# Attention's q and k rows in 64-partition strips, one head each, with scores of two heads side by side and three banks for maxima

**Trace summary.** How to read it: one execution, slowest core, us unless ns; L and a number is a source line. 1 busy time by engine, 2 the same in 40 slices (tenths; PEclk the granted TensorE clock), 3 DMA queues, 4 the chain that set the end, 5 groups by cost and what they waited for, 6 DMA issues and landing times.

```text
span 227.2 us, 3094 instructions; the slowest of 8 cores (220.5 to 227.2 us)
## 1 busy us (share of the span) xinstructions
PE 195.0 (86%) x1152; PEld 129.7 (57%) x1152; DVE 146.5 (64%) x293; ACT 107.5 (47%) x167; POOL 45.0 (20%) x57
## 2 busy tenths in 40 slices
PE   0099799999792996999899999999999899999981
PEld 0098556676440423677555544343268799999950
DVE  0036789474659365558999758858146978788552
ACT  2038912203232103443289736758785764454362
POOL 6000000001059900002131670039800000000000
PEclk9999969999999699999999999999999999999997
DMA  6999999998789806758790000000000000000002
GB/s 116 274 323 346 327 331 331 330 317 239 222 276 330 375 3 234 325 197 226 206 157 5 2 0 4 2 0 1 4 0 0 3 0 0 4 0 4 0 0 92
DMA packets 8119, 31.84 MB, mean 140 GB/s; under 512 B 1140, under 2 KB 2332, under 8 KB 5544
## 3 DMA queue, kind: packets, MB, share of 16 engines
q1 hardware_dynamic: 7112, 30.26, 41.5%
q10 hardware_dynamic: 992, 1.38, 2.5%
HBM read 28.97 MB, written 2.62 MB: 139 GB/s over the span
## 4 chain that ended last, share of the span: by engine, by line
PE 59%; DVE 19%; ACT 9%; DMA 6%; SPq 4%; issue 2%; ACTq 0%; DVEq 0%
PE pair L962 19%; DVE mx L865 9%; PE pair L1175 7%; DMA up_raw<-in_up_wT 6%; PE gate_ps L962 4%; PE pair L1160 4%; PE val_ps L962 4%; PE pair L1165 4%; SPq L314 4%; PE gen_down_ps L999 3%; PE gen_up_ps L999 3%; DVE rows_hi L731 2%; PE y_ps L1049 2%; DVE xres L659 1%; ACT L449 1%
## 5 line engine op out<-in xcount | busy, mean ns | idle before, releaser
L865 DVE TENSOR_REDUCE mx<-pair 128x1 f32<-128x512 f32 x64 | 42.4, 689 | 10.6 <-PE pair L1160 10.4
L449 ACT ACTIVATE pbuf<-pair 128x1024 f32<-128x1024 f32 x32 | 32.4, 1026 | 18.6 <-PE pair L1170 9.5
L1160 PE MATMUL pair<-kpad,qring 128*128 128x512 f32 x64 | 28.4, 452 | 1.9 <-DVE mx L865 0.8
L1165 PE MATMUL pair<-qring,kpad 128*128 128x512 f32 x64 | 23.0, 411 | 0.8 <-ACT pbuf L449 0.8
L1160 PEld LDWEIGHTS pair<-kpad,qring 128*128 128x128 f32 x64 | 11.8, 187 | 19.5 <-DVE mx L865 16.2
L1175 PE MATMUL pair<-pbuf,vaug 128*32 128x512 f32 (+1 forms) x160 | 16.4, 515 | 0.0
L1165 PEld LDWEIGHTS pair<-qring,kpad 128*128 128x128 f32 x64 | 11.5, 188 | 6.4 <-ACT pbuf L449 2.8
L435 POOL TENSOR_TENSOR diag<-neg_ident,mx 128x512 fp32r<-128x512 f32 x6 | 6.6, 1102 | 41.1 <-DVE mx L865 32.3
L377 POOL TENSOR_TENSOR rows_lo<-xres,rows_hi 128x256 fp32r<-128x256 f32 x3 | 2.4, 805 | 59.6 <-DVE rows_hi L731 59.6
L449 ACT ACTIVATE qT<-qT_ps 128x1024 bf16<-128x1024 bf16 x4 | 4.1, 1024 | 20.4 <-PE qT_ps L1039 20.4
L449 ACT ACTIVATE p_hi<-pf 128x256 fp32r<-128x256 f32 x16 | 6.7, 418 | 12.2 <-DVE pf L659 12.2
(11 more groups left out here) (238 smaller groups left out, 495.2 us busy)
## 6 DMA issues: line engine op xcount, KB each, us to landing
chunk<-in_gen_w SPq DMA_DIRECT2D x16, 1024.0 KB, 15.0
up_raw<-in_up_wT SPq DMA_DIRECT2D x4, 512.0 KB, 12.8
down_raw<-in_down_wT SPq DMA_DIRECT2D x1, 1024.0 KB, 14.9
fgate_raw<-in_gate_wT SPq DMA_DIRECT2D x1, 1024.0 KB, 5.9
fhid_raw<-in_hid_wT SPq DMA_DIRECT2D x1, 1024.0 KB, 8.1
fout_raw<-in_out_wT SPq DMA_DIRECT2D x1, 1024.0 KB, 10.1
k_parts<-k_stage SPq DMA_DIRECT2D x2, 512.0 KB, 3.2
qring<-q_parts SPq DMA_DIRECT2D x3, 256.0 KB, 4.2
```

The source lines that it names most:

```text
L449: return nc.scalar.activation(out, in_, fn, **kw)
L865: v.tensor_reduce(mx[:, n:n + 1], mx_ps[:, qt % 2], AX, ALU.max).then_inc(S["mx"], 1)
L1160: mm(mx_ps[:, qt % 2], qring[:, hd // 2, qt * P:(qt + 1) * P], kpad[:, hd, :], start=True, stop=True) \
L1165: return mm(st_ps[kt // 2][:, kt % 2], kpad[:, hd, kt * P:(kt + 1) * P], qring[:, hd // 2, :], start=True, stop=hd >= EARLY)
```

**Old kernel.**

| what | value |
|---|---|
| time, median of 2 runs | 237.77 us (228.43 to 247.12) |
| the profiled execution's own time | 229.23 us |
| its span on the slowest core (core 2; the others 220.5 to 225.6) | 227.2 us |
| TensorE, busy share of the span | 86% (195.0 us) |
| VectorE | 64% (146.5 us) |
| ScalarE | 47% (107.5 us) |
| GpSimd | 20% (45.0 us) |
| granted TensorE clock, mean of the span on core 2 | 0.979 |
| 110 to 122 us: TensorE / VectorE / ScalarE busy | 11.47 / 11.70 / 9.36 us of 12 |
| 134 to 146 us: TensorE / VectorE / ScalarE busy | 11.55 / 9.15 / 7.71 us of 12 |
| 158 to 164 us: TensorE / VectorE / ScalarE busy | 6.00 / 0.17 / 4.72 us of 6 |

**Reference program.**

```python
def _attention(x, W_q, W_k, W_v, W_o):
    b, l, dm = x.shape                  # 8, 512, 256
    d_head = dm // N_HEADS              # 16 heads of 16
    scale = sqrt(N_HEADS / dm)
    def split(y):
        return y.reshape(b, l, N_HEADS, d_head).transpose(0, 2, 1, 3)
    q, k, v = split(x @ W_q.T), split(x @ W_k.T), split(x @ W_v.T)
    attn = jax.nn.softmax(scale * jnp.einsum('bnqd,bnkd->bnqk', q, k), axis=-1)
    o = jnp.einsum('bnqk,bnkd->bnqd', attn, v)
    return o.transpose(0, 2, 1, 3).reshape(b, l, dm) @ W_o.T
```

**Patch.** The 48 rows of one head now lie in a strip of 64 partitions: heads 2c and 2c+1 of pair c have rows 0 to 47 and 64 to 111 of one block, for q and for k alike, and row 48 of a strip carries the maximum. `kpad` with its zeroes is replaced by `kring` of half the size; a score product contracts over 48 or 49 partitions, starting at partition 0 or 64. The loop goes over pairs and key blocks: two score products, one for each head of the pair, write to the two halves of a PSUM pair, and one Exp covers both. The maxima use three banks in turn, and the turned maxima take their turn in the same banks. Pairs 0, 1 and 7 have their maximum taken off by the diagonal, pairs 2 to 6 by the row (before: heads 0 to 5 by the diagonal, pairs 3 to 7 by the row). `pbuf` has 8 slots instead of 6. The filling products before the loop (`keep_busy(7, ...)`) are gone, GpSimd builds the selection matrices earlier and takes over the normalising of the second group of heads, and the sync queue instead of ScalarE's issues the loads of q's rows (6 instead of 3).

```diff
@@ -36,16 +36,19 @@
 NC2 = NH // 2
 SLOTS = 3
 SLOT_PARTS = {"q": (0, 0, 1), "k": (0, 1, 0)}
-MAX_ROW = SLOTS * 2 * DH
+STRIP = 64
+MAX_ROW = SLOTS * DH
 SPREAD_PAIRS = 2
-EARLY = 6
-NSLOT = 6
-
-AHEAD = (3, 5, 6, 8, 9, 10, 11, 12, 13, 14, 15, 16, 16, 16, 16, 16)
-TURN = {4: 3, 6: 4, 8: 5, 10: 6, 12: 7}
-WEIGH = {(0, 1): 0, (1, 0): 1, (1, 1): 2, (2, 0): 3}
-EVAC = (7, 11, 15)
-SPREAD = (11, 15)
+ROW_PAIRS = (2, 3, 4, 5, 6)
+DIAG_PAIRS = (0, 1, 7)
+NSLOT = 8
+NMX = 3
+
+PACE = (20, 29, 38, 47, 56, 65, 69, 69)
+TURN = {(c - 1, 2): c for c in ROW_PAIRS}
+SPREAD = {9: 0, 13: 1}
+WEIGH = {(c, kt): (c // 2 - 1, kt) for c in (2, 4, 6) for kt in range(KT)}
+EVAC = {(2 * G + 3, 0): G for G in range(NG - 1)}
...
@@ -56,6 +59,14 @@
 
 (C_NORM, C_GA, C_BA, C_AA, C_GF, C_BF, C_AF, C_LIN) = range(8)
 (V_BD, V_BU, V_OB, V_W, V_B, V_LB) = range(6)
+
+MX_ITEMS = []
+for _hd in range(NH):
+    for _qt in range(KT):
+        MX_ITEMS.append((_hd, _qt))
+        if _hd % 2 == 0 and _hd // 2 - 1 in ROW_PAIRS and _qt == 1:
...
@@ -257,14 +268,17 @@
         l1d_ps = y_ps
         l1u_ps = [pair[0][:, k] for k in range(KD)]
         mean_ps = pair[1][:, 0]
-        qk_ps = {("q", 0): pair[1][:, 1], ("k", 0): pair[2][:, 0], ("q", 1): pair[2][:, 1], ("k", 1): pair[3][:, 0]}
+        qk_ps = {("q", 0): pair[1][:, 1], ("k", 0): pair[2][:, 0], ("q", 1): pair[2][:, 1], ("k", 1): pair[3][:, 1]}
         QK = [(n, m) for m in range(2) for n in "qk"]
-        rows_ps = [pair[1][:, 1], pair[2][:, 0], pair[2][:, 1]]
+        rows_ps = [[pair[1][:, 1], pair[2][:, 0]], [pair[1][:, 1], pair[2][:, 0]]]
         rnt_ps = pair[0][:, 0, 0:KT]
-        v_ps = [pair[3][:, 1], pair[1][:, 0]]
-        mx_ps = pair[0]
+        v_ps = [pair[3][:, 0], pair[1][:, 0]]
+        mx_ps = [pair[0][:, 0], pair[0][:, 1], pair[3][:, 1]]
         st_ps = pair[1:3]
-        turn_ps = pair[3][:, 1, 0:P]
+
+        def mx_bank(item):
+            return mx_ps[MX_ITEMS.index(item) % NMX]
+
         halves = [(hh, slice(hh * L // 2, (hh + 1) * L // 2)) for hh in range(2)]
         av_ps = pair[3][:, 0]
...
@@ -296,15 +310,13 @@
         def load_rows(queue, n, m):
 
             c0, c1 = (m * NC2 // 2, (m + 1) * NC2 // 2) if m else (SPREAD_PAIRS, NC2 // 2)
+            ring = qring if n == "q" else kring
             for slot, part in enumerate(SLOT_PARTS[n]):
-                rows = slice(2 * DH * slot, 2 * DH * (slot + 1))
-                heads = parts[n][:, part].rearrange("(c r) q -> r c q", r=2 * DH)[:, c0:c1]
-                if n == "q":
-                    queue.dma_start(qring[rows, c0:c1].bitcast(F32), heads).then_inc(S["ring1" if m else "q0_ring"], 16)
-                for s in range(2 * (n == "k")):
-                    one = slice(rows.start + DH * s, rows.start + DH * (s + 1))
-                    queue.dma_start(kpad[one, 2 * c0 + s:2 * c1:2].bitcast(F32), heads[DH * s:DH * (s + 1)]) \
-                        .then_inc(S["ring1" if m else "k0_ring"], 16)
+                heads = parts[n][:, part].rearrange("(c s r) q -> s r c q", s=2, r=DH)
+                for s in range(2):
+                    row = STRIP * s + DH * slot
+                    queue.dma_start(ring[row:row + DH, c0:c1].bitcast(F32), heads[s][:, c0:c1]) \
+                        .then_inc(S["ring1" if m else f"{n}0_ring"], 16)
 
         block = ctx.enter_context(nc.Block())
...
@@ -427,21 +435,28 @@
                 pool.wait_ge(S["on_hi"], G + 1)
                 sub(on_lo[G][:], on[:], on_hi[G][:].bitcast(F32)).then_inc(S["on_lo"], 1)
 
-            for hd in range(EARLY):
-
-                pool.wait_ge(S["mx"], KT * (hd + 1))
-                if hd >= 2:
-                    pool.wait_ge(S["st"], 2 * (hd - 1))
-                g.tensor_tensor(diag[hd % 2][:], neg_ident[:].unsqueeze(1).broadcast_to([P, KT, P]),
-                                mx[:, KT * hd:KT * (hd + 1)].unsqueeze(2).broadcast_to([P, KT, P]), ALU.mult) \
-                    .then_inc(S["diag"], 1)
+            def diagonals(c, before):
+
+                for hd in (2 * c, 2 * c + 1):
+                    pool.wait_ge(S["mx"], KT * (hd + 1))
+                    if before:
+                        pool.wait_ge(S["st"], KT * before)
+                    g.tensor_tensor(diag[hd % 2][:], neg_ident[:].unsqueeze(1).broadcast_to([P, KT, P]),
+                                    mx[:, KT * hd:KT * (hd + 1)].unsqueeze(2).broadcast_to([P, KT, P]), ALU.mult) \
+                        .then_inc(S["diag"], 1)
+
+            diagonals(0, 0)
+            diagonals(1, 1)
             pool.wait_ge(S["wo_hi"], 1)
             sub(w_lo["o"][:], raw_w["o"][:], w_hi["o"][:].bitcast(F32)).then_inc(S["wo_lo"], 1)
             ffn_low(0)
             ffn_low(1)
+            ffn_low(2)
             heads_out(0)
-            for i in range(2, len(FW)):
+            for i in range(3, len(FW)):
                 ffn_low(i)
+            heads_out(1)
+            diagonals(7, 2)
 
         @block.scalar
...
@@ -574,32 +588,30 @@
                     f(fw_piece(fw_hi, n, half), fw_piece(fw_raw, n, half), ACT.Copy).then_inc(S["fw_hi"], 1)
 
             every = slice(0, L)
-            for hd in range(NH):
-                if hd == GH:
-                    act.wait_ge(S["stored1"], 32)
-                for half in range(2):
-                    if hd >= NSLOT:
-                        act.wait_ge(S["av"], KT * ((hd - NSLOT) // GH) + 2 * (half + 1))
-                    act.wait_ge(S["st"], 2 * hd + half + 1)
-                    f(pbuf[:, hd % NSLOT, 2 * half:2 * half + 2], st_ps[half][:], ACT.Exp, scale=float(DH) ** -0.5) \
+            for c in range(NC2):
+                for kt in range(KT):
+                    i, slot = KT * c + kt, 2 * c % NSLOT
+                    if 2 * c + 2 > NSLOT:
+                        act.wait_ge(S["av"], KT * (c // 2 - 2) + kt + 1)
+                    if i == 3 * KT:
+                        act.wait_ge(S["stored1"], 32)
+                    act.wait_ge(S["st"], i + 1)
+                    f(pbuf[:, slot:slot + 2, kt], st_ps[kt % 2][:], ACT.Exp, scale=float(DH) ** -0.5) \
                         .then_inc(S["exp"], 1)
-                    if half == 0 and hd in TURN:
-                        row_of_maxima(TURN[hd])
-                    if half == 0 and hd in EVAC:
-                        heads_evac(EVAC.index(hd))
-                if hd < 3:
-                    high_ffn(2 * hd, 2 * hd + 2)
-                if hd == 3:
+                    if (c, kt) in TURN:
+                        row_of_maxima(TURN[c, kt])
+                    if (c, kt) in EVAC:
...
@@ -1140,35 +1150,50 @@
             def set_out_rows(c):
 
                 if c == 0:
-                    pe.wait_ge(S["sel"], 9 * SPREAD_PAIRS)
-                for i, n in enumerate("qkk"):
-                    pe.wait_ge(S["qk_lo"], "qk".index(n) + 1)
+                    pe.wait_ge(S["sel"], 12)
+                for i, n in enumerate("qk"):
+                    pe.wait_ge(S["qk_lo"], i + 1)
                     if c:
-                        pe.wait_ge(S["rows_first"], 3 * (c - 1) + i + 1)
-                    elif i == 2:
-                        pe.wait_ge(S["qk_f"], 3)
+                        pe.wait_ge(S["rows_first"], 2 * (c - 1) + i + 1)
                     for part in range(2):
-                        ins = mm(rows_ps[i], sel[:, c, i, part], stage[n, 0][:, part], start=part == 0, stop=part == 1)
+                        ins = mm(rows_ps[c][i], sel[:, i, c, part], stage[n, 0][:, part], start=part == 0, stop=part == 1)
                     ins.then_inc(S["rows_ps"], 1)
 
+            def mx_free(item):
+
+                at_item = MX_ITEMS.index(item)
+                if at_item >= NMX:
+                    kind, which = MX_ITEMS[at_item - NMX]
+                    if kind == "turn":
+                        pe.wait_ge(S["mrow"], ROW_PAIRS.index(which) + 1)
+                    else:
+                        pe.wait_ge(S["mx"], KT * kind + which + 1)
+
+            def strip(hd, rows):
+                return slice(STRIP * (hd % 2), STRIP * (hd % 2) + rows)
 
             def max_scores(hd, qt):
 
-                n = KT * hd + qt
-                if n >= 2:
-                    pe.wait_ge(S["mx"], n - 1)
-                mm(mx_ps[:, qt % 2], qring[:, hd // 2, qt * P:(qt + 1) * P], kpad[:, hd, :], start=True, stop=True) \
-                    .then_inc(S["mx_ready"], 1)
-
-            def scores(hd, kt):
-
-                return mm(st_ps[kt // 2][:, kt % 2], kpad[:, hd, kt * P:(kt + 1) * P], qring[:, hd // 2, :],
-                          start=True, stop=hd >= EARLY)
-
-            def less_max(hd, kt):
-
-                return mm(st_ps[kt // 2][:, kt % 2], ones_r[:], diag[hd % 2][:].rearrange("p t q -> p (t q)"),
-                          start=False, stop=True)
+                mx_free((hd, qt))
+                mm(mx_bank((hd, qt)), qring[strip(hd, MAX_ROW), hd // 2, qt * P:(qt + 1) * P],
```

(169 more changed lines are left out.)

40 lines of the change are left out of this document (21 added, 19 removed).

**After the run.** The changed kernel takes 257.37 us (median of 11 runs, 253.08 to 270.57); in the same comparison the kernel before takes 228.09 us (median of 10, 226.38 to 247.12). The profiled execution of the changed kernel took 256.73 us, with a span of 254.9 us on its slowest core against 227.2 us.

The account below looks back on a forecast made before the run. VectorE was to set attention's pace: last maximum about 153 us instead of 157.5, then 7 to 8 us, last Exp near 160.5 instead of 166.1. That takes 5.6 us off 229.2: 223.6 us, between 218.5 and 229.5.

Parts of the forecast that it names:

- TensorE's pace: Attention stage: TensorE steps from one 128x512 product to the next every 0.23 us; eight weigh-value instructions take 0.99 us.
- The overlap of the two strips: Attention's 64 score products run as 32 side-by-side pairs; if the strips overlap, 7.4 us of TensorE goes.
- The saving of 32 steps: Score products in attention: 32 x 0.23 = 7.4 us of TensorE removed if the two strips overlap.
- VectorE sets the pace, last maximum at 153 us: Attention maxima: 64 x 0.69 = 44.2 us plus 5.1 us other work; last maximum about 153 instead of 157.5.
- The tail, 7 to 8 us from the last maximum to the last Exp: End of attention: two diagonals, one score product and four Exps of 1.03 us; last Exp near 160.5 instead of 166.1.
- the 8.6 us of before: End of attention in the kernel before: time from last maximum (157.5) to end of last large Exp (166.1).
- two diagonals: In the tail behind the last maximum: GpSimd builds two diagonals, 1.1 us each.
- The strongest other side: Attention: no strip overlap, 24 switches at 0.2 us cost 4.8 us, late diagonals; about 234 us; slower given 0.10.

**Why the prediction was wrong.**

The prediction said 223.6 us, faster, within 218.5 to 229.5 us; measured were 257.4 us against 228.1 us, a ratio of 1.1151.

**The step that failed: TensorE's pace.** The forecast carried the 0.23 us between two 128x512 products over to the new kernel and only counted how many there would be. That step had been read at a granted clock of 1.00. In the changed kernel's attention the granted clock of the slowest core is 0.50 for 90 us (104 to 194 us), the step is 0.43 us, and eight weigh-value instructions take 1.86 us instead of 0.99. This is the main cause of the loss, and it comes from the height of the products: with the products for scores and maxima of the old kernel cut from 128 to 64 partitions, and nothing else altered but a factor in the Exp, the time went from 229.1 to 263.25 us and the clock to 0.50 in most of the loop; with the same products of the changed kernel put back to 128 partitions, and its new order, banks and loads kept, the time went from 254.9 us (median of four runs) to 240.5 us (one run) and the clock to 0.951 or more on every core. With only the maxima put back it took 248.6 us at a mean clock of 0.888 to 0.922, with only the scores put back 271.3 us at 0.827 to 0.887: both kinds of short product cost clock. The missing filler was not the cause: putting those full-height products back ahead of the loop gave 256.7 us, and taking them out of the old kernel changed nothing (ratio 1.0038, 0.9988 to 1.0087). It is the height that is addressed and not the rows with data in them, as far as these runs go: the old kernel held its clock although some 80 of the 128 rows of `kpad` are zero for each head, and the changed kernel, with the same 48 rows of data and the zero rows gone, did not. No run changed the zero rows alone.

The Trainium skill says in "TensorE: Matmul & The Clock Gate", under "The HAM clock gate", that the throttled 1.2 GHz state is the default and that activity releases it. The trace agrees on the two levels, but being busy was not enough to leave the lower one here: TensorE was busy for 12.00 us of 12 and stayed at it (core 3, 110 to 122 us, clock 0.50).

**The overlap of the two strips: right.** Forecast was that two score products side by side cost the time of one. At the low clock the pair takes 0.43 us, just as one product for a maximum does. The saving of 32 steps is there, but a doubled price of all other steps swamps it. The Trainium skill says in "TensorEngine Tiling (Array Packing)", "Key Properties", that tiles run in parallel and that a change of tiling mode drains the engine. The traces agree with both: two score products side by side take 0.43 us together, and a change of height costs extra, 0.72 us instead of 0.43 for a strip product behind a full-height one at the low clock. With full-height maxima between them a side-by-side pair and one maximum took 0.85 us at the full clock, where three full-height products took 0.70 us.

**VectorE sets the pace, last maximum at 153 us: wrong, even apart from the clock.** The forecast let VectorE run from maximum to maximum without a wait, with a third bank as the reason, and so put its idle time at nothing. In the changed kernel the last maximum ended at 185.6 us, and VectorE stood idle for 45.1 us ahead of its maxima. With all products at full height, and so at nearly the full clock, it was still 27.4 us (10.6 us before). Third bank or not, TensorE issues the maxima by its table, and those of the last head come one for each key block of pair 6. TensorE itself stood idle for 14.0 us ahead of its products for scores, maxima and subtraction (2.7 us before): four times for 0.9 to 1.0 us until a row of maxima was in place, as each turn stands shortly ahead of the scores that need it, and once for 3.4 us where the filler had stood. That version took 240.5 us, 11.4 us more than the kernel before. No run separated the new order from the dips of the clock (0.955 on its slowest core against 0.979 before), but the traces bound them: from the first diagonal to the end of the last large Exp the kernel before takes 63 us, the changed one 89 to 94 us, and the version at full height 73.1 us on a core whose mean clock was 0.95 from 98 to 172 us. With two levels, that mean leaves some 7 us at half speed, which cost at most 4 us (an estimate), so at least 6 of the 10 us left over come from the order and its waits.

**The tail, 7 to 8 us from the last maximum to the last Exp: nearly right in size, in part by luck.** It was 194.5 - 185.6 = 8.9 us at the low clock, and 7.3 us with all products at full height. But the 8.6 us of before, from which the forecast took its measure, were misread: they end with an Exp that two more follow, and the tail was 168.4 - 157.5 = 10.9 us. The forecast also counted two diagonals; one of them was built 11 us earlier, ahead of the last maximum. And the last Exps began 1.9 to 2.1 us apart, mostly set by TensorE's products at the low clock, where the forecast counted the 1.03 us that one Exp takes.

**The strongest other side: right in sign, far too small.** As the worst case the prediction had the strips not overlapping, 0.2 us for each change of height, and diagonals that come late behind GpSimd's other work, and came to 234 us. The strips overlapped, and the changes of height cost 0.2 us at the full clock. The last diagonal did come late, but not behind other work: GpSimd had stood idle for 9.92 us until the last maximum was there. The clock was not in the list, and full height alone gave back 14.5 of the 26.8 us (254.9 - 228.1), although it also gave up the overlap. Nothing in the trace before has a product of less than full height in a long stream, so the carry-over of 0.23 us stood on no row.

**What to carry to other kernels.**

A step between products that was read at full height is good for full height only: before packing small contractions into strips, run the old kernel with nothing but the shorter operands and look at the granted clock (here 229.1 us became 263.25). A busy share of 100 per cent did not mean the full clock; read the two side by side, stage by stage. In these runs one change of height (0.2 us) ate nearly all that one overlap gained (0.23 us), so strips want neighbours of the same height. And a row that goes by way of another engine and a DMA, 2.6 us here, wants that much other work issued between it and its user.

**What the runs showed of the hardware that was not expected.**

- TensorE busy for 84.4 of 90 us, with products over 48 or 49 partitions between others of full height, stayed at a granted clock of 0.50 for all of them on the slowest core of the changed kernel. The clock is back at 1.00 when the full-height products of the next stage come (mean 0.82 from 194 to 200 us, 1.00 behind). In the old kernel with 64 partitions it was 0.50 in most of the loop from 112 us on, with some 10 us at 1.00 in between (153 to 163 us, core 2); what brought it back there and not here is open.
- Cutting the contraction from 128 to 64 partitions made a kernel slower by 34 us, although two such products took 0.46 us while the clock was still full, as two of full height do.
- A change between strip and full height costs 0.29 us at the low clock and 0.2 us at the full one.
